# Attention loop: plain scores two batches ahead, max rows one batch ahead, shifted scores ahead of the last queries' products

## What was changed

In TensorE's order, all three parts of `scores` now run two batches ahead, where parts 1 and 2 were one batch ahead and part 0 was two ahead, at the end of the batch. `maxrows` of the next batch moves from the end of a batch to its middle, and writes bank 4 in place of bank 3. `shifted(b, 0)` moves between the main products and the last queries' products of the batch before, and `scores(b + 2, 0)` stands behind these. The main products signal a semaphore of their own, `p_pm`, on which ScalarE's copies into `pw` wait; the copy into `plw` waits for the last queries' products. VectorE's order follows. Two dummy matmul passes (`keep_warm`) per batch move from `shifted` to `maxrows`.

```diff
@@ ScalarE
                     if b and not hf:
-                        act.wait_ge(p_pv, b)
+                        act.wait_ge(p_pm, b)
...
                 act.wait_ge(a_ex, 5 * b + 5)
+                if b:
+                    act.wait_ge(p_pv, b)
                 nc.scalar.copy(plw[:, 0, :, :, :]...
@@ VectorE
-                V.tensor_copy(mT[:, b % 2, :], bank(3)[0:2 * H, 0:T]).then_inc(d_mT, 1)
+                V.tensor_copy(mT[:, b % 2, :], bank(4)[0:2 * H, 0:T]).then_inc(d_mT, 1)
...
             for part in range(3):
                 maxima(0, part)
+            keep_maxrows(0)
+            for part in range(3):
+                maxima(1, part)
             for b in range(B):
-                if b + 1 < B:
-                    maxima(b + 1, 0)
+                if b + 2 < B:
+                    maxima(b + 2, 0)
                 if b:
                     normalise(b - 1)
                 if b + 1 < B:
-                    maxima(b + 1, 1)
+                    keep_maxrows(b + 1)
                 exp_lo(b, 0)
                 exp_lo(b, 1)
-                if b + 1 < B:
-                    maxima(b + 1, 2, lo_of=b)
-                for u in range(2 if b + 1 == B else 4, 5):
-                    exp_lo(b, u)
+                if b + 2 < B:
+                    maxima(b + 2, 1)
+                exp_lo(b, 2)
+                exp_lo(b, 3)
+                if b + 2 < B:
+                    maxima(b + 2, 2)
+                exp_lo(b, 4)
@@ TensorE, shifted
-                    pe.wait_ge(d_mT, b + 1)
-                if b and part == 1:
-                    pe.wait_ge(a_ex, 5 * b)
-                    keep_warm(4, 1)
                 if b or part == 1:
                     pe.wait_ge(a_ex, 5 * b + (-1, 2, 0)[part])
-                if b and part == 2:
-                    keep_warm(4, 1)
+                if part == 2:
+                    pe.wait_ge(d_mT, min(b + 2, B))
@@ TensorE, maxrows
                 if b:
-                    pe.wait_ge(a_ex, 5 * b - 1)
-                o = bank(3)[0:2 * H, 0:T]
+                    pe.wait_ge(a_ex, 5 * b - 5)
+                    keep_warm(4, 2)
+                o = bank(4)[0:2 * H, 0:T]
@@ TensorE, the loop
             for part in range(3):
                 scores(0, part)
-            scores(1, 0)
             maxrows(0)
+            for part in range(3):
+                scores(1, part)
             for b in range(B):
                 if b:
                     weigh_main(b - 1)
+                shifted(b, 0)
+                if b:
                     weigh_rest(b - 1)
+                if b + 2 < B:
+                    scores(b + 2, 0)
                 if b >= 2:
                     attended(b - 2)
-                shifted(b, 0)
                 if b + 1 < B:
-                    scores(b + 1, 1)
+                    maxrows(b + 1)
                 shifted(b, 1)
-                if b + 1 < B:
-                    scores(b + 1, 2)
+                if b + 2 < B:
+                    scores(b + 2, 1)
                 shifted(b, 2)
                 if b + 2 < B:
-                    scores(b + 2, 0)
-                if b + 1 < B:
-                    maxrows(b + 1)
+                    scores(b + 2, 2)
```

More of the change, by code:

```diff
@@ L336, in early_fusion_block @@
         p_xT = sem("xnT_done"); p_v = sem("v_done"); p_qk = sem("qk_done"); p_S = sem("S_done"); p_St = sem("St_done")
-        p_mT = sem("mT_done"); p_pv = sem("pv_done"); p_aT = sem("attnT_done"); p_pj = sem("proj_done")
+        p_mT = sem("mT_done"); p_pv = sem("pv_done"); p_pm = sem("pv_main_done"); p_aT = sem("attnT_done"); p_pj = sem("proj_done")
         p_x2 = sem("x2T_done"); p_lg = sem("logits_done"); p_inv = sem("slots_inverted"); p_cnt = sem("counts_done")
@@ L947, in _, with maxima @@
             V.tensor_tensor(rows_h[:, BP, :], bank(6, D), rows_h[:, BP, :], ALU.add).then_inc(d_bp, 1)
-            def maxima(b, part, lo_of=None):
+            def maxima(b, part):
                 dve.wait_ge(p_S, 3 * b + part + 1)
@@ L969, in maxima, with keep_maxrows @@
                                        op0=ALU.mult, op1=ALU.subtract).then_inc(d_mc, 1)
-                if lo_of is not None:
-                    exp_lo(lo_of, 2)
-                    exp_lo(lo_of, 3)
+            def keep_maxrows(b):
                 dve.wait_ge(p_mT, b + 1)
@@ L1396, in weigh_main @@
                         for x, y in TERMS:
-                            mm(main[:, hd, :], pw[:, x, hd, :], Vm[:, z, y, hd, :], start=(hd == 0 and x + y == 0),
-                               stop=(hd == H - 1 and x == 1))
+                            last = mm(main[:, hd, :], pw[:, x, hd, :], Vm[:, z, y, hd, :], start=(hd == 0 and x + y == 0),
+                                      stop=(hd == H - 1 and x == 1))
+                last.then_inc(p_pm, 1)
             def weigh_rest(b):
```

## The computation

```python
q = split_heads(x @ wq + bq); k = split_heads(x @ wk + bk); v = split_heads(x @ wv + bv)
att = jnp.einsum('bhqd,bhkd->bhqk', q, k) * scale
att = jnp.where(causal[None, None], att, -jnp.inf)
att = jax.nn.softmax(att, axis=-1)
y = jnp.einsum('bhqk,bhkd->bhqd', att, v)
```

## Baseline

| what | value |
|---|---|
| median of 3 runs (lowest to highest) | 670.12 us (668.12 to 671.18) |
| time of the profiled execution, its span | 670.1 us, 668.3 us |
| TensorE, VectorE, ScalarE, GpSimd busy over the span | 78%, 63%, 48%, 43% |
| busy in 265 to 290 us, attention: TensorE, VectorE, ScalarE, GpSimd | 21.13, 20.59, 19.69, 12.68 of 25 us |
| granted clock of TensorE in that stretch, DMA traffic | 0.93, 119 GB/s |
| products of the main queries, first and last start | 169.8 and 322.4 us |
| starts of the first exponential in three batches | 285.04, 295.02, 305.51 us |
| ScalarE from the start of one to its next wait (285.04 to 292.71) | 7.7 us |
| VectorE's waits listed for 180 to 310 us, 13 batches | 21.7 us (9.2 + 4.7 + 3.8 + 2.7 + 1.3) |

### Its profile

How to read it: one execution, slowest core, us unless ns; L and a number is a source line. 1 busy time by engine, 2 the same in 40 slices (tenths; PEclk the granted TensorE clock), 3 DMA queues, 4 the chain that set the end, 5 groups by cost and what they waited for, 6 DMA issues and landing times.

```text
span 668.3 us, 14869 instructions
## 1 busy us (share of the span) xinstructions
PE 520.5 (78%) x5357; PEld 340.8 (51%) x5358; DVE 423.0 (63%) x925; ACT 322.0 (48%) x604; POOL 287.4 (43%) x315
## 2 busy tenths in 40 slices
PE   2396249953888888888898189999999999999785
PEld 1385114531555655555677145665555555565364
DVE  1766964543888888786576856665555655566143
ACT  2031164421687786786415006555555555555152
POOL 9601000052645644635204138888766666562100
PEclk8598558985899998899876579999999999999989
DMA  9700002598367765522102116445445444450462
GB/s 220 196 1 0 1 1 66 213 185 225 87 150 159 143 140 130 117 63 65 50 0 94 48 63 215 163 157 169 149 141 172 151 147 142 141 173 33 152 203 79
DMA packets 48362, 80.25 MB, mean 120 GB/s; under 512 B 6458, under 2 KB 35252, under 8 KB 47924
## 3 DMA queue, kind: packets, MB, share of 16 engines
q0 software_dynamic: 14352, 46.69, 22.7%
q1 hardware_dynamic: 33504, 32.42, 19.4%
q10 hardware_dynamic: 452, 0.40, 0.3%
HBM read 61.97 MB, written 17.38 MB: 119 GB/s over the span
## 4 chain that ended last, share of the span: by engine, by line
PE 50%; DMA 14%; DVE 13%; ACT 13%; issue 6%; SPq 3%; POOL 1%; POOLq 0%; DVEq 0%; ACTq 0%
PE ps L1528 16%; PE ps L1549 8%; DMA out<-arena 3%; ACT arena L709 3%; DMA qk_scratch<-weights 3%; DMA weights<-in_x 3%; PE ps L1538 3%; PE ps L1224 2%; PE ps L1458 2%; ACT xn L704 2%; PE ps L1272 2%; DVE shared_c L922 1%; PE ps L1379 1%; PE ps L1520 1%; PE ps L1289 1%
## 5 line engine op out<-in xcount | busy, mean ns | idle before, releaser
L1528 PE MATMUL ps<-weights,shared_c 128*128 x516 | 125.3, 379 | 13.9 <-issue 13.1
L1528 PEld LDWEIGHTS ps<-weights,shared_c 128*128 128x128 f16 x516 | 47.4, 98 | 55.6 <-issue 15.9
L762 ACT COPY arena<-ps 128x1024 f16<-128x1024 f16 x43 | 43.5, 1012 | 50.9 <-PE ps L1538 50.9
L1549 PE MATMUL ps<-weights,arena 128*128 x516 | 64.2, 274 | 0.0
L623 POOL DMA_INDIRECT y_scratch<-shared_c,dst_i x43 | 43.5, 1012 | 44.4 <-DVE shared_c L1139 41.6
L608 POOL DMA_INDIRECT arena<-in_b,tab x43 | 51.8, 1204 | 21.4 <-DVE shared_c L1150 14.9
L1379 PE MATMUL ps<-identb,onesb 128*128 128x512 bf16 x182 | 58.0, 414 | 0.0
L757 ACT COPY shared_c<-ps 128x512 f16<-128x512 f16 x43 | 25.2, 586 | 67.3 <-PE ps L1520 67.3
L596 POOL DMA_INDIRECT shared_c<-x_scratch,src_i x43 | 40.9, 950 | 37.3 <-DVE tab L1122 24.5
L1150 DVE TENSOR_TENSOR shared_c<-ps,arena 128x512 f32<-128x512 f32 x43 | 29.7, 691 | 37.6 <-PE ps L1528 37.6
L1549 PEld LDWEIGHTS ps<-weights,arena 128*128 128x128 f16 x516 | 47.3, 97 | 8.3
(11 more groups left out here) (258 smaller groups left out, 1236.8 us busy)
## 6 DMA issues: line engine op xcount, KB each, us to landing
stage<-in_L_ffn_W POOLq DMA_DIRECT2D x24, 256.0 KB, 3.2
weights<-in_L_ffn_W POOLq DMA_DIRECT2D x24, 256.0 KB, 3.8
qk_scratch<-weights SPq DMA_DIRECT2D x8, 564.0 KB
arena<-qk_scratch SPq DMA_DIRECT2D x32, 141.0 KB, 4.4
weights<-in_x SPq DMA_DIRECT2D x3, 1024.0 KB, 15.0
v_scratch<-weights SPq DMA_DIRECT2D x17, 136.0 KB, 4.3
x_scratch<-shared_c SPq DMA_DIRECT2D x3, 768.0 KB, 3.7
arena<-qk_scratch SPq DMA_DIRECT2D x32, 70.5 KB, 4.7
```

The source lines that it names most:

```text
L762: nc.scalar.copy(sT[:, t.z, :, :, :].rearrange("p s m n -> p (s m n)"), bank(2).bitcast(fp16)).then_inc(a_sT, 1)
L1528: last = mm(o, xt[:, z, x, k, :], wres[:, s, bass.ds(e, 1), c:c + HID].rearrange("p e n -> p (e n)"), start=(k + x + s == 0), stop=(k == K ...
L1549: last = mm(o, sT[:, t.z, x, m, :], wres[:, s, bass.ds(e, 1), c:c + D].rearrange("p e n -> p (e n)"), start=False, stop=(m == MH - 1 and x ...
```

## Timing with the edit

Slower: a run takes 2.4% more time than it did.

The kernel after takes 687.0 us (684.9 to 687.4, 4 runs) against 670.65 us of the kernel before, measured beside it: a ratio of 1.024, 95% interval 1.020 to 1.028. It is 16 us slower. The profiled execution took 687.4 us, its span is 685.2 us.

The account below looks back on a forecast made before the run. The prediction took VectorE's chain to bound the loop: 8.3 + 1.5 + 0.2 = 10.0 us a batch, the period staying near that. Only the ends gained, 2 to 3 us once: 670 less 3 is 667 us, range 657 to 677.

Parts of the forecast that it names:

- 8.3 us of VectorE's work: Attention loop: VectorE's work in each batch, the largest part of the forecast period of 10.0 us.
- the new tie: Attention loop: VectorE's last low part, last queries' products, scores, next maxima; VectorE idles about 1.5 us there each batch.
- all three engines are busy for over 80% of the loop: Attention loop, sixteen batches at about 10 us each: ScalarE, VectorE and TensorE all busy over 80% of the time.
- ScalarE's idle time: Before each batch's first exponential, 2.4 us each (31.8 us in 13 batches); forecast to move mostly to ScalarE's later waits.
- The ends: Loop's ends: one set of maxima, 3.9 us of VectorE, moves to the loop's head; gain 2 to 3 us, once.
- batch 14: Near the loop's end: forecast to go at ScalarE's 7.7 us, as one set of maxima leaves the loop.
- The slower case: Tied chain costs 0.5 us more per batch than the waits it replaces: 14 batches, 677 us; chance of slower 0.24.
- no named case: Cases named: tied chain 0.5 us a batch longer, 677 us; VectorE's work overlapping better, 0.7 us a batch, 657 us.

## Looking back

### Why the prediction was wrong

**Main cause.** TensorE's clock is low for a good part of the attention loop, 0.83 of its full rate on average against 0.96 before, and the slow stretch lies on VectorE's chain. The change makes TensorE stand 1.66 us in every batch, waiting for VectorE to empty the two banks of the scores, and in nine of 11 turns of the loop its clock then falls from 2.4 to 1.2 GHz. With six dummy passes in that wait, and the order otherwise untouched, the kernel took 666.5 us (ratio 0.998, 0.994 to 1.001, to the kernel before), the clock was 1.00 in place of 0.83 and every turn took 10.09 us in place of 11.44. The forecast was 667 us; without the passes it is 687.0 us. With only two passes moved into the wait and none added, the wait was 1.1 us, the clock 0.89 and the time 676.4 us. So the low clock is shown as the cause, and the wait as a part of what lowers it. Not the only one: with the third part of the scores moved between the halves of the main products, no wait of TensorE was longer than 0.6 us, and the clock still was 0.85 and the time 679.7 us. What decides whether the clock falls stays open.

**The period.** The prediction summed a turn of the loop as 8.3 us of VectorE's work, 1.5 us for the new tie (VectorE's last low part, then the last queries' products and the scores on TensorE, then VectorE's next maxima) and 0.2 us, so 10.0 us. At the full clock the turn took 10.09 us, with a wait of 1.72 us at the tie: this term was right to 0.2 us. On average the turn took 11.44 us and the wait 3.0 us. The step that failed is the tacit one: that TensorE's pieces keep the length that they had in the trace of before. There was no term for the clock, although the trace had turns of 10.5 to 10.6 us at a clock of 0.84, and no term for TensorE's idle time. The change asks TensorE for the third part of the scores while VectorE still takes the maxima of the second; in the kernel before, the longest of TensorE's listed waits in the loop were 0.3, 0.5 and 0.7 us. The Trainium skill, "TensorE: Matmul & The Clock Gate", section "A second HAM failure mode: psum-queue depth-cycling", tells of short idle spells between groups of matmuls which make the clock swing, so that throughput suffers. The rows agree as far as the swing goes: 1.00, 0.67, 0.50 and 0.96 in consecutive stretches.

**The price of a low clock.** In turns with a short fall, to a mean of 0.84 or 0.85, it is about double in the new order: a turn before loses 0.5 to 0.6 us, one after 1.05 us. TensorE's run from the third part of the scores to the next first part was 5.1 us at the full clock and 7.4 us in the worst turn, all of it between two maxima of VectorE. With the first scores taken from behind the last products, the clock stayed at 0.82 but the turn fell from 11.44 to 10.64 us (675.4 us). In turns with a long fall it is not shown to be higher: turns after at 0.72 or 0.73 lose 2.3 to 2.5 us, and two turns at 0.71 and 0.73 of the kernel before with two dummy passes a batch taken out lost 1.7 and 2.7 us. That kernel ran at a clock of 0.90 with turns of 10.51 us and lost 0.6% (0.2 to 1.0%). So the greater part of the loss is how often the clock falls, nine of 11 turns in place of three of 12. An estimate: at the old order's prices (0.55 us in five turns, 2.2 us in four of 11) it would be 1.05 us a turn of the measured 1.35.

**ScalarE's idle time.** The forecast was that it mostly moves to later waits. It did: its wait for the shifted scores fell from 31.8 us in 13 batches to 17.6 in 12, and it now waits 21.7 us for VectorE's low parts. That all three engines are busy for over 80% of the loop, as the prediction opens, holds for TensorE (86%) and VectorE (82%) and not for ScalarE (75%, all over 180 to 305 us before); its sum did not use it.

**Why the gain was absent even at the full clock.** The prediction named the tie as the reason, and it was a part of it. With the clock held by the six passes, putting the first scores ahead of the last products, which undoes the tie, brought the turn from 10.09 to 9.59 us, and the kernel to 657.8 us (ratio 0.983, 0.978 to 0.989). VectorE's wait fell by 1.4 us, the turn by 0.5 us only; VectorE's busy time rose by 0.6 us.

**The ends.** The prediction put batch 14, which has no maxima, at ScalarE's 7.7 us, for 2 to 3 us of gain at the ends. With six passes in the wait and the clock held, the two last steps between normalisations took 10.0 and 9.4 us (302.3, 312.3, 321.6), so that reason was wrong: a batch without maxima is bound by more than ScalarE's work. The output projection did begin 1.9 us earlier in that run (325.6 against 327.5), of which 0.7 us were there at the first normalisation. What made the rest was not isolated.

**The risk.** The slower case named was a tie 0.5 us too long, 677 us (14 batches counted from 670 us; from the forecast of 667 it would be 674). At the full clock the tie was 0.2 us longer than put. What made the kernel slower was the clock, which no named case held.

### What to carry to other kernels

When an order changes on a TensorE that is 85% busy, list TensorE's new waits as well as those of the bound engine, and look at turns of the trace at each clock. The difference between them is the price of a lowered clock. At 0.84 to 0.85 it was higher in the order with more of TensorE's work between two steps of the bound engine (1.05 against 0.5 to 0.6 us). Dummy passes are worth trying where the waits are in the new order: six in the wait gave back 18 us, and two moved there, with no pass added, 7 us. Two engines that share one pair of PSUM banks take turns here, for which TensorE stood 1.66 us a batch; real work that was moved into one such wait opened another. A shorter wait is no proof that the clock holds: read the granted clock itself.

### What the runs showed of the hardware

The same wait of 1.66 us did not always lower the clock: it was 1.00 in two of 11 turns, 0.85 in five and 0.72 or 0.73 in four, with the same 183 matmuls of TensorE in each. Nor did it take so long a wait: in the run with the third scores moved between the halves of the main products, with none over 0.6 us, seven of 11 turns had a clock of 0.74 to 0.85. Once fallen, the clock held at 0.50 through six microseconds in which TensorE was busy without a break (279.70 to 285.70). Filling the wait took 1.47 us of TensorE a batch, and every turn took the 10.09 us of the undisturbed ones.
